# Ternary weights and split maxima on GpSimd, weighing in 32-column matmuls, in an attention and feed-forward kernel

**Profile.** The page is one execution under the profiler, slowest core; times in us unless marked ns, Lnnn a source line. Parts: engine busy times, 40 slices in busy tenths (PEclk is TensorE's granted clock), DMA queues, the critical chain, the costliest instruction groups (busy, mean ns, idle before and its releaser), DMA issues.

```text
span 1985.7 us, 43625 instructions; the slowest of 8 cores (1971.8 to 1985.7 us)
## 1 busy us (share of the span) xinstructions
PE 1830.6 (92%) x15372; PEld 993.1 (50%) x15372; DVE 1401.1 (71%) x1996; ACT 1005.8 (51%) x1163; POOL 841.6 (42%) x621
## 2 busy tenths in 40 slices
PE   4889999799998999999898887999999999999998
PEld 2344444455665665656565554544444444444443
DVE  6757767788888888878787777665566666665554
ACT  4266554477777787877777775422222222222221
POOL 3535544476676777777776778000000000000000
PEclk9999999999999999999999998999999999999999
DMA  8789895655644353544436353132222222223211
GB/s 274 213 267 266 263 261 172 168 151 140 173 134 128 88 130 96 132 105 118 105 98 129 82 128 81 46 62 60 54 54 70 53 54 53 70 60 69 38 38 53
DMA packets 194795, 235.13 MB, mean 118 GB/s; under 512 B 127374, under 2 KB 153102, under 8 KB 188046
## 3 DMA queue, kind: packets, MB, share of 16 engines
q1 hardware_dynamic: 170396, 129.57, 25.4%
q10 hardware_dynamic: 13824, 67.12, 11.4%
q0 software_dynamic: 10368, 35.66, 6.9%
HBM read 175.70 MB, written 33.78 MB: 105 GB/s over the span
## 4 chain that ended last, share of the span: by engine, by line
PE 56%; POOLq 11%; POOL 10%; issue 9%; DVE 5%; ACT 3%; DMA 3%; DVEq 2%; ACTq 1%; SPq 0%
PE lp L1697 22%; PE dp L1714 10%; PE kqp L1434 6%; POOL wpn L753 5%; POOLq L755 5%; POOLq L760 4%; PE vp L1452 4%; PE mp L1526 3%; POOL wdS L766 3%; PE cp L1639 3%; DVE pm L1167 3%; PE ob L1615 2%; PE st L1567 1%; PE ob L1624 1%; PE st L1578 1%
## 5 line engine op out<-in xcount | busy, mean ns | idle before, releaser
L969 ACT ACTIVATE pT<-st 128x1024 bf16<-128x1024 f32 x512 | 504.7, 1023 | 224.0 <-PE st L1578 163.5
L1167 DVE TENSOR_REDUCE pm<-mp 128x2 f32<-128x1024 f32 (+2 forms) x376 | 430.2, 1144 | 92.9 <-PE mp L1526 57.7
L1526 PE MATMUL mp<-kS,qS 64*128 64x512 bf16 x1248 | 295.2, 352 | 62.8 <-DVE pm L1167 51.3
L1175 DVE TENSOR_REDUCE pm<-mp 128x1 f32<-128x512 f32 x376 | 256.4, 682 | 62.8 <-PE mp L1526 41.4
L1001 ACT ACTIVATE sgb<-lp,pm 128x512 f32<-128x512 f32 x128 | 88.3, 690 | 413.9 <-PE lp L1697 413.9
L1567 PE MATMUL st<-fold,steps_s 64*128 64x512 bf16 (+1 forms) x1152 | 244.8, 370 | 33.6 <-ACT pT L969 20.8
L802 POOL TENSOR_SCALAR pm<-pm 128x1 f32<-128x1 f32 x32 | 7.0, 217 | 581.3 <-DVE pm L1221 581.3
L1697 PE MATMUL lp<-wgS,xqT 128*128 128x512 fp8e4 x1024 | 243.6, 381 | 3.4 <-DMA xqT<-xq_s 3.4
L1329 DVE SCALAR_TENSOR_TENSOR hbuf<-lp,pm,sgb 128x512 f32<-128x512 f32 x128 | 96.1, 751 | 212.7 <-PE lp L1697 209.0
L1578 PE MATMUL st<-qS,kS 64*128 64x256 bf16 (+1 forms) x2304 | 243.4, 265 | 0.0
L1697 PE MATMUL lp<-wuS,xqT 128*128 128x512 fp8e4 x1024 | 243.1, 380 | 0.0
(11 more groups left out here) (157 smaller groups left out, 2630.2 us busy)
## 6 DMA issues: line engine op xcount, KB each, us to landing
xin<-x SPq DMA_DIRECT2D x32, 512.0 KB, 8.1
wab<-wgt ACTq DMA_DIRECT2D x16, 1024.0 KB, 8.6
wab<-wut ACTq DMA_DIRECT2D x16, 1024.0 KB, 7.5
wdS<-wdt ACTq DMA_DIRECT2D x32, 512.0 KB, 4.2
wst<-wgt POOLq DMA_DIRECT2D x32, 512.0 KB, 4.9
wsg<-wdt ACTq DMA_DIRECT2D x32, 512.0 KB, 3.9
wst<-wut POOLq DMA_DIRECT2D x32, 512.0 KB, 4.8
kt<-ro SPq DMA_DIRECT2D x32, 256.0 KB, 6.1
```

Of the source, the lines that this page charges most:

```text
L969: e.activation(pT[:, pb:pb + 1024], st[:, pa:pa + 1024], AF.Exp, scale=0.125).then_inc(s_exp, 1)
L1167: e.reduce_max(bass.AP(pm, po, [[64, 128], [8, 2]]), bass.AP(mp, 0, [[1536, 128], [512, 2], [1, wid]]), axis=AX).then_inc(v_mx, 1)
L1175: e.reduce_max(pm[:, po:po + 1], src, axis=AX).then_inc(v_mx, 1)
L1526: i = e.matmul(buf[:, o:o + w], qS[b][lo:hi, s * 128:(s + 1) * 128], kS[b][lo:hi, ko:ko + w], start=(hf == 0 or half == 1), stop=(not tail ...
```

**Old kernel.**

| what | value |
|---|---|
| time, median of 3 runs | 1999.72 us (1997.95 to 2000.82) |
| the profiled execution | 1987.21 us, span of its slowest core 1985.7 us |
| busy, TensorE / VectorE / ScalarE / GpSimd | 1830.6 / 1401.1 / 1005.8 / 841.6 us |
| first gate-up matmuls of the chain of waits | from 1260.95 us |

**Computes.**

```python
x = L0_attn_x                                   # (4, 4096, 1024) float32
x = x + _layernorm(_L0_attn_ref(_layernorm(x), wqkv, wo))        # 16 heads of 64, causal
x = x + _layernorm(_L0_ffn_ref(_layernorm(x), w_gate, w_up, w_down))   # 1024 -> 4096 -> 1024
...
def _weight_quant(w):                           # ternary weights
    scale = 1.0 / jnp.clip(jnp.mean(jnp.abs(w)), 1e-05)
    wq = jnp.clip(jnp.round(w * scale), -1.0, 1.0) / scale
...
def _act_quant(x):
    scale = 127.0 / jnp.clip(jnp.max(jnp.abs(x), axis=-1, keepdims=True), 1e-05)
    xq = jnp.clip(jnp.round(x * scale), -128.0, 127.0) / scale
```

**Patch.** Weighing of head pairs 0 to 6 uses four column groups of 32: eight value matmuls and four ones matmuls for a step instead of four and four; each head's denominator comes in two partial sums that VectorE adds. All 96 ternary pieces are made by GpSimd by scaling, rounding with a large constant, clamping and subtracting; ScalarE issues their loads into three buffers. The split of each unit's maxima is made by GpSimd (`unit_maxima`) in place of VectorE. Normalization of a head pair is placed at step 19 of the next one.

```diff
+CTX_STEP = {FIRST_STEP[8 * hp + 8] + 19: hp for hp in range(7)}
+STORE_STEP = {x + 6: hp for x, hp in CTX_STEP.items()}
+W_STEP = {30 + 28 * m // 5: m for m in range(96)}
...
+        def unit_maxima(m):                      # GpSimd
+            o = (m % NM) * 128
+            top = bass.AP(mt, NM * 128 + (m % 4) * 32,
+                          [[(NM + 1) * 128, 128], [2, 2], [1, 2]])
+            halves = mt[:, o:o + 128].bitcast(BF16).rearrange(
+                "p (s a c) -> p s a c", s=2, a=2)
+            e.wait_ge(v_nm, m + 1)
+            if m >= NM:
+                e.wait_ge(d_fold[(m - NM) % NF], 16 * ((m - NM) // NF + 1))
+            e.tensor_copy(halves[:, :, :, 1], top)
+            e.drain()
+            e.tensor_tensor(halves[:, :, :, 2], halves[:, :, :, 1], top,
+                            ALU.subtract)
+            e.drain().then_inc(g_st, 1)
...
         def ternary(m):                          # GpSimd
             wi, r = divmod(m, 32)
-            t = wst[:, (m % 2) * 1024:(m % 2 + 1) * 1024]
+            t = w_buf[m % 3]
             q = w_q[wi][:, r * 1024:(r + 1) * 1024]
-            e.wait_ge(d_w[m % 2], 16 * (m // 2 + 1))
-            e.tensor_scalar(wpn[:, 0:1024], t, wthr[:, wi:wi + 1], None,
-                            ALU.is_gt)
-            e.tensor_scalar(wpn[:, 1024:2048], t, wthr[:, 2 + wi:3 + wi],
-                            None, ALU.is_lt)
-            e.drain()
-            if m + 2 < 64:
-                load_w(m + 2)
-            e.tensor_tensor(q, wpn[:, 0:1024], wpn[:, 1024:2048],
+            e.wait_ge(d_w[m % 3], 16 * (m // 3 + 1))
+            e.tensor_scalar(t, t, wscl[:, wi:wi + 1], cc[:, 1:2], ALU.mult,
+                            ALU.add)
+            e.drain()
+            e.tensor_scalar(t, t, MAGIC + 1.0, MAGIC - 1.0, ALU.min, ALU.max)
+            e.drain()
+            e.tensor_tensor(q, t, bass.AP(cc, 1, [[4, 128], [0, 1024]]),
                             ALU.subtract, saturate=False)
             e.drain().then_inc(g_w, 1)
-
-        def add_signs(r):
...
         for x in range(NX):
+            for k in range(ev0, EVENT_UPTO[x]):
+                if k in ENDS_AT:
+                    unit_maxima(ENDS_AT[k])
+            ev0 = EVENT_UPTO[x]
             if x in CTX_STEP:
                 normalize(CTX_STEP[x])
-            if x - 8 in SIGN_HIGH:
-                add_signs(SIGN_HIGH[x - 8])
             if x in WO_STEP:
                 load_wo(WO_STEP[x])
-            if m < 64 and x * 64 >= m * NX:
+            if x - 4 in W_STEP:
+                m = W_STEP[x - 4]
+                e.wait_ge(v_thr, 1 + m // 64)
                 ternary(m)
...
-        def sign_low(r):                         # ScalarE
...
-        def sign_high(r):
...
+        def load_w(m):                           # ScalarE
...
+            if m >= 3:
+                e.wait_ge(g_w, m - 2)
+            e.dma_start(wst[:, (m % 3) * 1024:(m % 3 + 1) * 1024], w
+                        ).then_inc(d_w[m % 3], 16)
...
+            if x in W_STEP and W_STEP[x] >= 3:
+                load_w(W_STEP[x])
...
                 m = ENDS_AT[k]                   # VectorE, maximum(k)
-                if m >= NM:
-                    e.wait_ge(d_fold[(m - NM) % NF], 16 * ((m - NM) // NF + 1))
+                if m >= 4:
+                    e.wait_ge(g_st, m - 3)
                 e.drain()
...
-                e.reduce_max(bass.AP(mt, NM * 128, [[w, 128], [64, 2],
-                                                    [32, 2]]),
-                             parts, axis=AX, negate=True)
-                e.reduce_max(halves[:, :, :, 1], parts, axis=AX)
-                e.drain()
-                with nc.allow_low_precision(reason="second half of a split"):
-                    e.tensor_reduce(
...
+                e.reduce_max(bass.AP(mt, NM * 128 + (m % 4) * 32,
+                                     [[(NM + 1) * 128, 128], [2, 2], [1, 2]]),
+                             parts, axis=AX).then_inc(v_nm, 1)
...
+            if hp < 7:                           # TensorE, weigh(x)
+                for hf in range(2):
+                    vo = (i // 4) * 1024 + hf * 512 + (i % 4) * 128
+                    for q in range(4):
+                        po = pb + (2 * (q // 2) + hf) * w
+                        e.matmul(
+                            ob[32 * q:32 * q + 32, c0:c0 + w],
+                            vS[b][:, vo + 32 * q:vo + 32 * q + 32],
+                            pT[:, po:po + w], start=(i == 0 and hf == 0),
+                            stop=(i == 2 * u + 1 and hf == 1),
+                            skip_group_check=True)
+                for q in range(4):
+                    hf, a = q // 2, q % 2
+                    po = pb + (2 * a + hf) * w
+                    m = e.matmul(
+                        ob[32 * q:32 * q + 32, 256 + c0:256 + c0 + w],
+                        onesb[:, 0:32], pT[:, po:po + w], start=False,
+                        stop=(i == 2 * u + 1), skip_group_check=True)
+                m.then_inc(t_pv, 1)
+                return
...
-        e.wait_ge(g_w, 64)
-        e.wait_ge(g_sg, 32)
+        e.wait_ge(g_w, 96)                       # TensorE, ahead of gate_up
```

More of the change, by code:

```diff
@@ L31 @@
 NEARLY = 24
-SIGN_AT = 0.5 + 2.0 ** -24
 def is_own(c):
@@ L143 @@
 REC_STEP = {FIRST_STEP[8 * hp + 8] + 11: hp for hp in range(7)}
-CTX_STEP = {FIRST_STEP[8 * hp + 8] + (28 if hp < 6 else 21): hp
-            for hp in range(7)}
-STORE_STEP = {x + 5: hp for x, hp in CTX_STEP.items()}
+CTX_STEP = {FIRST_STEP[8 * hp + 8] + 19: hp for hp in range(7)}
+STORE_STEP = {x + 6: hp for x, hp in CTX_STEP.items()}
+W_STEP = {30 + 28 * m // 5: m for m in range(96)}
 TAIL_STEP = {max(FIRST_STEP[57 + u] + 4, FIRST_STEP[56] + 36 + 4 * u): u
@@ L154 @@
 DN_STEP = {FIRST_STEP[8 * hp + 8] + 6: hp for hp in range(7)}
-RB_STEP = {FIRST_STEP[8 * hp + 8] + 13 + (5 if hp < 6 else 2) * a: (hp, a)
+RB_STEP = {FIRST_STEP[8 * hp + 8] + 13 + 2 * a: (hp, a)
            for hp in range(7) for a in range(2)}
 WO_STEP = {FIRST_STEP[56] + 8 + 3 * p: p for p in range(8)}
-SIGN_LOW = {182 + 12 * k: k for k in range(32)}
-SIGN_HIGH = {187 + 12 * k: k for k in range(32)}
-SIGN_LOAD = {177 + 12 * k: k for k in range(32)}
 LAST_FILL = next(x for x in range(NX) if EVENT_UPTO[x] == NE)
@@ L187, in build_nc @@
     ctx_h = nc.dram_tensor("ctx", [128, 8 * NT], BF16, kind="Internal")
-    den_h = nc.dram_tensor("den", [8 * 2, 2048], F32, kind="Internal")
+    den_h = nc.dram_tensor("den", [8 * 4, 2048], F32, kind="Internal")
     rec_h = nc.dram_tensor("rec", [8 * 2, 2048], F32, kind="Internal")
@@ L219, in build_nc @@
     wm127 = sbuf(es, "wm127", [128, 3], F32)
-    wthr = sbuf(es, "wthr", [128, 4], F32)
     cc = sbuf(es, "cc", [128, 4], F32)
@@ L248, in build_nc @@
     ctb = sbuf(esM, "ctb", [128, 2048], BF16)
[L249 to L253, removed]
+    dn = sbuf(esM, "dn", [128, 128], F32)
+    wst = sbuf(esM, "wst", [128, 3 * 1024], F32)
     esM.close()
@@ L321, in build_nc @@
     d_rb = sem("d_rb")
-    d_w = [sem("d_w%d" % i) for i in range(2)]
-    d_ws = sem("d_ws")
+    d_w = [sem("d_w%d" % i) for i in range(3)]
     d_sm = [sem("d_sm%d" % i) for i in range(4)]
@@ L337, in build_nc @@
     g_w = sem("g_w")
-    g_sg = sem("g_sg")
     g_ctx = sem("g_ctx")
+    g_st = sem("g_st")
     v_rec = sem("v_rec")
@@ L353, in build_nc @@
     s_ev = sem("s_ev")
-    s_lo = sem("s_lo")
-    s_hi = sem("s_hi")
     s_silu = sem("s_silu")
@@ L454, in turn_maxima @@
         def turn_maxima(n):
-            e.wait_ge(v_nm, n + 1)
+            e.wait_ge(g_st, n + 1)
             if n >= NF:
@@ L539, in store_den @@
             e.dma_start(
-                den_h.ap()[2 * hp:2 * hp + 2, :],
-                bass.AP(ev, b * 4096 + 2048, [[64 * 8192, 2], [1, 2048]])
+                den_h.ap()[4 * hp:4 * hp + 4, :],
+                bass.AP(ev, b * 4096 + 2048, [[32 * 8192, 4], [1, 2048]])
             ).then_inc(d_den, 16)
@@ L546, in load_den @@
             e.dma_start(
-                dn[:, 0:32],
-                bass.AP(den_h, hp * 4096, [[32, 128], [1, 32]])
+                dn[:, 0:64].rearrange("p (h f) -> p h f", h=2),
+                bass.AP(den_h, hp * 8192, [[32, 128], [4096, 2], [1, 32]])
             ).then_inc(d_dn, 16)
@@ L554, in store_rec @@
                 bass.AP(rec_h, hp * 4096, [[32, 128], [1, 32]]),
-                dn[:, 32:64]).then_inc(d_rec, 16)
+                dn[:, 96:128]).then_inc(d_rec, 16)
         def broadcast_rec(hp, a):
@@ L664, in program_gpsimd @@
         e.memset(cc[:, 1:2], MAGIC)
-        e.memset(cc[:, 2:3], -SIGN_AT)
-        e.memset(cc[:, 3:4], SIGN_AT)
         e.memset(frq[:, 0:1], 10000.0)
@@ L722, in program_gpsimd @@
                 rope_sum(kq_index(c, j, False))
+                if c == NCH - 1:
+                    for k in range(6 * j, 6 * j + 6):
+                        if k in ENDS_AT:
+                            unit_maxima(ENDS_AT[k])
                 if n < 32:
```

(70 more changed lines are left out.)

**Outcome.** The edit cost 0.75% of the run time.

The changed kernel took 2017.0 us (median of 10 runs), the kernel before 2001.63 us beside it (median of 10): ratio 1.0075, 95% interval 1.0048 to 1.0102. The change makes the kernel about 15 us slower. The profiled execution took 2008.32 us, its slowest core 2006.8 us.

The account below looks back on a forecast made before the run. GpSimd, with 875 us of work, was to become the bound and hide TensorE's 55 us: about 23 us slower, plus a few for waiting maxima, giving 2025 us, 8 times in 10 between 1962 and 2080; slower: 0.57.

Parts of the forecast that it names:

- about 23 us for GpSimd's work ending late: End of attention: GpSimd's work ends near 1284 us, while the feed-forward part, which waits for it, began at 1261 us before.
- GpSimd becomes the bound: In attention: 875 us of GpSimd work, 763 of it ninety-six ternary pieces at 7.95 us, sets the pace and hides TensorE's saving.
- The rival named in the forecast: GpSimd's float32 multiply-add and min-max passes cost about 1.5 us each; time near 1972 us; faster by over 0.2% given 0.38.
- A few more for maxima that stand behind an 8 us piece: GpSimd's order in attention: units' maxima, with three steps of lead, wait behind ternary pieces, adding a few us.
- Four column groups of 32 run side by side: Weighing on TensorE: four 32-column matmuls run together, so twelve take three slots of 0.115 us instead of four.
- At most 55 us: TensorE's saving from 32-column weighing over some 450 full and 56 half steps, expected to be hidden behind GpSimd.
- nine tenths busy in nearly every slice of attention: TensorE sets the pace in attention before the change, at nine tenths or more in nearly every slice, VectorE close behind.

**Why the prediction had the direction right and its main term wrong.**

Main cause of the outcome: the change put a unit's split of maxima (a unit is 256 queries of a head pair), 0.4 us of work whose result TensorE needs soon, into GpSimd's order behind 4 us ternary pieces, a 4.5 us normalization and the loads of the output weight. TensorE's wait for the turned maxima rose from 8.7 to 52.3 us. With the split alone put back on VectorE that wait was 11.9 us and the kernel took 1969.62 us, 0.9878 (0.9856 to 0.9899) of the time before, against 1.0075 (1.0048 to 1.0102) with it on GpSimd: a loss of some 40 us, more than the some 25 us that the rest of the change gains. With weighing in 64 columns in both kernels the same move was worth 44 us (1.0158 and 0.9938).

- **The time.** Forecast 2025 us (1962 to 2080) and slower; measured 2017.0 us beside 2001.63 us. The forecast sum was about 23 us for GpSimd's work ending late and a few for the maxima; the first is nothing and the second about 40, with some 25 us gained beside it. That the time comes out near is luck: errors that cancel.
- **"GpSimd becomes the bound", by 875 us of work: wrong, and this is the step that failed.** The two scalar passes of a ternary piece were priced like comparisons, 2.85 and 2.84 us; multiply-add took 1.195 us and min-max 1.040 us, the subtraction 1.892 us (2.26 forecast). A piece is 4.13 us and not 7.95, ninety-six are 396 us and not 763. The sixty-four splits are 26 us and not 50. In attention GpSimd was busy 460.7 of 920 us. Its last piece ended at 1266.7 us, before the last exponential, and the feed-forward part began at 1284.7 us without waiting for it. The rival named in the forecast, passes of about 1.5 us and a faster kernel near 1972 us, was near on this price; it missed the queue. The Trainium skill, "GPSIMD Engine Reference", section "Elementwise — side-by-side cycle accounting", gives 1.03 cycles an element where a loop body has at most two operations: by it 1024 elements at 1.2 GHz are an estimated 0.88 us before dispatch. The trace's 1.04 and 1.195 us lie 0.16 and 0.32 us above that, and the comparisons' 2.85 us is over three times as high. The same section has 4497 ns for a float32 `tensor_tensor` of 2048 elements; the trace shows 4517 ns for that size, with a bf16 result.
- **"A few more for maxima that stand behind an 8 us piece": the right mechanism, far too small.** It was given a few us and was worth about 40. A unit's place in the queue, not the engine's load, set it: unit 61 of 64 waited 18.6 us for a split of 0.4 us. With the normalization nine steps later for the first six of the seven head pairs the kernel took 2007.7 us (1.0059 against 1.0075, worth 3 us with 7 us of noise), and with the output weight's loads taken off GpSimd as well 1992.21 us (0.9977), the longest wait for the maxima down from 17.7 to 3.8 us. So in the last head pair the loads are what holds the queue, worth some 16 us. With 64-column weighing the late normalization was worth 18 us (1.0158 and 1.0070), so its part depends on the rest. The remaining 1% between the kernel without the loads and the one with the split on VectorE (0.9977 and 0.9878) was not taken apart by a run; in their profiles the wait for the maxima is 23.8 against 11.9 us, and TensorE's gaps without a recorded cause are 29.7 against 21.2 us.
- **Four column groups of 32 run side by side: right.** A full step's weighing (probabilities times values and ones) went from 0.46 to 0.34 us with twelve matmuls in place of eight. The Trainium skill, "TensorE: Matmul & The Clock Gate", section "Part 3: Packing small matmuls — row/col tiling", says that matmuls on different 32-column tiles run concurrently; the trace agrees, here with four of them.
- **"At most 55 us" from 32 columns, all hidden: partly.** With the split on VectorE 32 columns are worth 12 us (ratios 0.9938 and 0.9878, 9 us of noise): TensorE's busy time fell by 43.1 us, and 31.1 us came back as idle time, of which waits for VectorE's reductions are 11.3 and gaps without a recorded cause 15.2. With the split on GpSimd the form gave 17 us with the early normalization and nothing measurable with the late one. The forecast took TensorE to be nine tenths busy in nearly every slice of attention; seven of those nineteen slices show 7 or 8, and in all it was busy 803.4 of 901 us there.
- **Not forecast: a gain from the rest of the change.** With the split on VectorE and 64 columns the kernel took 0.9938 (0.9900 to 0.9976) of the time before. ScalarE loses 64 sign passes, and in the kernel before it had waited 11.9 us for GpSimd in four of them. TensorE's wait for exponentials is 7.9 us in that run and was 20.8 before, which is about the size of the gain; but which of the pieces, their loads and the normalization's place gives the 0.6% was not tried.

**What to carry to other kernels.**

Before a small operation on the critical path is moved to an engine with free time, list what stands ahead of it in that engine's order and what each of these waits for, and hold that against the lead that the consumer has: a half idle engine held a 0.4 us operation for 18.6 us. Price each pass of a general engine by a row of the same kind of operation: comparisons at 2.85 us say nothing of multiply-add at 1.2 us. And when an engine at 90% is made lighter, look at what would end last in its place; here a saving of 43 us of its busy time was worth 12.

**What the runs showed of the hardware.**

- Comparisons (`is_gt`, `is_lt`) of 1024 float32 elements took 2.85 and 2.84 us on GpSimd; multiply-add 1.195 us, min-max 1.040 us. Here two arithmetic operations in a pass cost less than half of one comparison; the comparisons wrote bf16 and the arithmetic float32, and what of the difference comes from that was not tried.
- Behind a load of the output weight that GpSimd issues itself the second pass after it came late: gaps of 6.04, 2.01 and 4.53 us stood between the first two passes of a piece in the changed kernel, and none over 0.2 us in the same stretch with the loads, of half the bytes, on SyncE.
- In the four kernels with 64-column weighing, the one before among them, TensorE had no gap over 2 us in attention without a recorded cause; in the four with 32 columns it had three to seven of 2.2 to 4.9 us. Some come at different steps, but one of 4.6 to 4.9 us stands in all four; it ends between 730.9 and 739.7 us, each time 10 to 12 us after the second of two DMAs is issued that send the reciprocals to 128 partitions. In all, such gaps are 4.5 to 6.3 us with 64 columns and 16.6 to 29.7 us with 32. Their cause is open.
- After the long waits TensorE worked at a lower granted clock: 0.50 in the 5 us behind the wait of 15.6 us (1202 to 1207 us), and 0.52 in the 5 us behind one of 5.4 us (1080.5 to 1085.5 us). So here a wait costs more than its length.
